# Reordering the Sync engine's transfers and widening the score buffers in a fused attention and FFN kernel

**Trace summary.** The page is one execution under the profiler, slowest core; times in us unless marked ns, Lnnn a source line. Parts: engine busy times, 40 slices in busy tenths (PEclk is TensorE's granted clock), DMA queues, the critical chain, the costliest instruction groups (busy, mean ns, idle before and its releaser), DMA issues. The chain is left out here.

```text
span 2492.9 us, 37081 instructions
## 1 busy us (share of the span) xinstructions
PE 2315.0 (93%) x13794; PEld 1282.0 (51%) x13794; DVE 1734.8 (70%) x2967; ACT 1451.7 (58%) x2820; POOL 150.0 (6%) x229
## 2 busy tenths in 40 slices
PE   8699999995999997799999999998599999999998
PEld 4444434442444443344344444432488888888886
DVE  3399999794999996799999899920445435534542
ACT  3336666573777775578777777867234433433342
POOL 0010000000000010000000100000000000000000
PEclk9769999796999999899999999979799999999999
DMA  8851100004100012210011100001501000001000
GB/s 272 286 156 41 29 29 29 29 27 116 57 29 29 29 44 72 84 57 29 29 34 27 50 10 5 6 5 53 201 26 33 9 25 34 8 25 34 8 9 9
DMA packets 81776, 130.07 MB, mean 52 GB/s; under 512 B 12480, under 2 KB 37824, under 8 KB 81616
## 3 DMA queue, kind: packets, MB, share of 16 engines
q1 hardware_dynamic: 73824, 115.01, 14.9%
q10 hardware_dynamic: 4608, 8.39, 0.9%
q0 software_dynamic: 3200, 4.75, 0.7%
HBM read 78.27 MB, written 50.40 MB: 52 GB/s over the span
## 5 line engine op out<-in xcount | busy, mean ns | idle before, releaser
L520 ACT ACTIVATE probs<-score_psum 128x512 f32<-128x512 f32 (+3 forms) x2304 | 1121.6, 567 | 501.6 <-PE score_psum L446 495.5
L542 DVE TENSOR_REDUCE chunk_max<-max_psum 128x1 f32<-128x512 f32 (+3 forms) x2176 | 1308.3, 667 | 109.7 <-PE max_psum L430 55.5
L427 PE MATMUL max_psum<-Ks,Qs 52*128 52x512 f32 (+3 forms) x2304 | 800.8, 440 | 87.3 <-DVE chunk_max L542 61.9
L446 PE MATMUL score_psum<-Qs,Ks 54*128 54x512 f32 (+3 forms) x2304 | 853.4, 456 | 4.9 <-ACT probs L520 4.2
L446 PEld LDWEIGHTS score_psum<-Qs,Ks 54*128 54x128 f32 x2304 | 390.9, 192 | 607.0 <-ACT probs L520 554.3
L463 PE MATMUL y_psum<-probs,Vs 128*32 128x512 f32 (+3 forms) x4608 | 600.2, 594 | 4.7 <-POOL probs L600 4.7
L427 PEld LDWEIGHTS max_psum<-Ks,Qs 52*128 52x128 f32 x2304 | 396.6, 195 | 167.1 <-DVE chunk_max L542 131.1
L826 PE MATMUL hid_psum<-hid_hi,w_late 128*128 128x512 f32 x1024 | 406.5, 397 | 0.0
L826 PE MATMUL hid_psum<-hid_lo,w_late 128*128 128x512 f32 x1024 | 404.5, 395 | 0.0
L974 DVE TENSOR_TENSOR hid_lo<-full_f,hid_hi 128x512 fp32r<-128x512 f32 x192 | 134.8, 702 | 270.9 <-ACT hid_hi L894 269.9
L892 ACT ACTIVATE full_f<-hid_psum,scales 128x512 f32<-128x512 f32 x128 | 88.2, 689 | 311.6 <-PE hid_psum L826 287.1
(11 more groups left out here) (63 smaller groups left out, 1022.2 us busy)
## 6 DMA issues: line engine op xcount, KB each, us to landing
parts_dram<-parts SPq DMA_DIRECT2D x32, 512.0 KB, 6.8
Qs<-parts_dram SPq DMA_DIRECT2D x192, 64.0 KB
Ks<-parts_dram SPq DMA_DIRECT2D x192, 64.0 KB, 2.5
w_stage<-ffn_w_dram SPq DMA_DIRECT2D x22, 512.0 KB, 5.4
ffn_w_copy_dram<-w_stage SPq DMA_DIRECT2D x22, 512.0 KB, 3.1
v_ones_dram<-v_ones SPq DMA_DIRECT2D x32, 256.0 KB, 5.5
Vs<-v_ones_dram SPq DMA_DIRECT2D x32, 256.0 KB, 2.8
yT_dram<-acc ACTq DMA_DIRECT2D x32, 256.0 KB, 4.0
```

The source lines that it names most:

```text
L427: mm = nc.tensor.matmul(max_psum[:, r % RINGS, at:at + w], Qs[rows, tb, slot, u * P:(u + 1) * P], Ks[rows, g % 2, c, slot, 0:w], start=Tru ...
L446: nc.tensor.matmul(score_psum[:, e % SLOTS, 0:TB - skip], Ks[rows, g % 2, s // SUB, slot, (s % SUB) * P:(s % SUB + 1) * P], Qs[rows, tb, s ...
L520: nc.scalar.activation(probs[:, e % PSLOTS, 0:TB - skip], score_psum[:, e % SLOTS, 0:TB - skip], ACT.Exp).then_inc(exp_done, 1)
L542: nc.vector.reduce_max(chunk_max[:, tb, half, slots[0]:slots[-1] + 1, u, c], max_psum[:, r % RINGS].rearrange("p (s k) -> p s k", s=len(sl ...
```

**Old kernel.**

| what | us |
|---|---|
| median of 3 runs (lowest to highest) | 2496.49 (2490.86 to 2498.46) |
| the profiled execution, its own time | 2495.03 |
| its span, first to last instruction | 2492.9 |
| PE busy | 2315.0 (93%) |
| VectorE (DVE) busy | 1734.8 (70%) |
| ScalarE (ACT) busy | 1451.7 (58%) |
| mean granted TensorE clock | 0.941 |

**Reference program.**

```python
att = einsum('bhtd,bhsd->bhts', q, k) / sqrt(D)
att = att + (alibi + causal) * slopes
y = einsum('bhts,bhsd->bhtd', softmax(att), v)
x = layernorm(x + y @ W_proj + b_proj)
h = silu((x @ w1.T) * s1) * ((x @ w2.T) * s2)
h = gelu((h @ h1.T) * t1);  h = gelu((h @ h2.T) * t2)
out = layernorm(x + (h @ w3.T) * s3)
```

**Modification.** In the loop of the Sync engine over the blocks, the store and load of the weight chunks now come ahead of `load_q`. The keys of group g + 1 are loaded during group g, one chunk after each block (the last two after block 6), for g = 1 and 2; those of groups 0 and 1 are loaded at the start as before. The loop ends one block earlier, at k = 30. The loads for the FFN (`w_proj`, `b_proj`, `s5`, `scales`, `w_early`) are issued inside the loop, at the end of block 25, and `load_rows` follows the loop. VectorE's `see_chunk` of chunk m moves from block m + 3 to block m + 4.

`max_psum` and `score_psum` become one tile `psum` of seven banks. Up to step 537 the scores use banks 4 to 6 as before. From step 538 (`alone` = 2152 in tiles) they use all seven: the first four tiles wait for the last four ring entries to leave their banks, all later ones for the exponential seven tiles earlier.

```diff
+    alone = 4 * max(n for n, ranges in enumerate(ring_at) if any(len(q) for q in ranges)) + 4
+    bank, before = [], []
+    for e in range(4 * len(steps)):
+        if e < alone + RINGS + SLOTS:
+            before.append(e - SLOTS if e < alone else e - RINGS - SLOTS)
+            bank.append(RINGS + e % SLOTS if e < alone else (len(ring) - alone + e) % RINGS if e < alone + RINGS
+                        else RINGS + (e - RINGS) % SLOTS)
+        else:
+            before.append(e - RINGS - SLOTS)
+            bank.append(bank[before[e]])
+    for e in range(alone, alone + RINGS):
+        before[e] = None
...
-        max_psum = ps("max_psum", [P, RINGS, TB], F32)
-        score_psum = ps("score_psum", [P, SLOTS, TB], F32)
+        psum = ps("psum", [P, RINGS + SLOTS, TB], F32)
...
-            for g in range(G):
-                for c in range(NT):
-                    k = NT * g + c
-                    if c == NT - 1 and g + 1 < G:
...
-                    sp.wait_ge(scores_ready, 4 * first_step[k + 1])
-                    if g + 1 < G:
-                        load_q(sp, g + 1, c)
-                    if c == NT - 1 and g + 2 < G:
-                        for kc in range(NT):
-                            load_k(sp, g + 2, kc)
-                    m = k - CHUNK_AT - 1
...
-                        sp.dma_start(w_stage[:, m % 2], dram["ffn_w"][m]).then_inc(chunk_loaded, DMA)
-
-            sp.dma_start(shared.w_proj[:], ...
+            for k in range(NTB - 1):
+                g, c = k // NT, k % NT
+                if c == NT - 1:
+                    for vc in range(NT):
+                        sp.wait_ge(pv_done, first_step[k] + SUB * (vc + 1) + PSLOTS // 4)
+                        load_v(sp, g + 1, vc)
+                sp.wait_ge(scores_ready, 4 * first_step[k + 1])
+                m = k - CHUNK_AT - 1
+                if 0 <= m < CHUNKS:
+                    sp.wait_ge(chunk_loaded, DMA * m + DMA)
+                    sp.dma_start(dram["ffn_w_copy"][m], w_stage[:, m % 2]).then_inc(chunk_stored, DMA)
+                m = k - CHUNK_AT
+                if 0 <= m < CHUNKS:
+                    if m >= 2:
+                        sp.wait_ge(seen_step, m)
+                        sp.wait_ge(chunk_stored, DMA * (m - 1))
+                    sp.dma_start(w_stage[:, m % 2], dram["ffn_w"][m]).then_inc(chunk_loaded, DMA)
+                if g + 1 < G:
+                    load_q(sp, g + 1, c)
+                if 1 <= g < G - 1 and c < NT - 1:
+                    load_k(sp, g + 1, c)
+                    if c == NT - 2:
+                        load_k(sp, g + 1, NT - 1)
+                if k == CHUNK_AT + CHUNKS + 1:
+                    sp.dma_start(shared.w_proj[:], ...
+                    (b_proj, s5, scales)
+                    sp.wait_ge(chunk_stored, DMA * CHUNKS)
+                    w_early = shared.w_early
+                    sp.dma_start(w_early[:], ...
 
             sp.wait_ge(y_stored[0], DMA * (NT * (G - 1) // 2 + 1) + 1)
             load_rows(sp, dram, shared, 0)
...
+            def bank_turn(e):
+                return e - before.index(None)
...
-                pe.wait_ge(exp_done, e + 1)
-                nc.tensor.matmul(score_psum[:, e % SLOTS, 0:TB - skip],
+                if before[e] is None:
+                    pe.wait_ge(ring_free, NRING + 1 + bank_turn(e))
+                else:
+                    pe.wait_ge(exp_done, before[e] + 1 + SLOTS)
+                nc.tensor.matmul(psum[:, bank[e], 0:TB - skip],
...
-                m = NT * g + tb - CHUNK_AT - 1
+                m = NT * g + tb - CHUNK_AT - 2
                 if s == SUB - 1 and 0 <= m < CHUNKS:
                     see_chunk(m)
```

More of the change, by code:

```diff
@@ L29 @@
 TB = 512
+RINGS = 4
+SLOTS = 3
 DMA = 16
@@ L261, in plan @@
     assert r == len(ring)
-    return steps, first_step, ring, ring_at
+    alone = 4 * max(n for n, ranges in enumerate(ring_at) if any(len(q) for q in ranges)) + 4
[10 more added lines that the diff above has]
+        before[e] = None
+    return steps, first_step, ring, ring_at, bank, before
 def attention(nc, dram, T, C, H, F, shared):
@@ L272, in attention @@
     ROWS = QK_ROWS + 2
-    steps, first_step, ring, ring_at = plan(NT, SUB, G)
+    steps, first_step, ring, ring_at, bank, before = plan(NT, SUB, G)
     NSTEP, NRING, NTB = len(steps), len(ring), G * NT
-    RINGS = 4
-    SLOTS = 3
     PSLOTS = 12
@@ L330, in attention @@
         CHUNK_AT = 2
[L331 removed]
+        assert CHUNK_AT + CHUNKS + 1 < NTB - 1
         def load_q(sp, g, c):
@@ L391, in _ @@
[L391 to L396, removed]
@@ L397, in _ @@
-            sp.dma_start(w_early[:], dram["ffn_w_copy"][0:w_early.shape[1]].rearrange("n p f -> p n f")
-                         ).then_inc(shared.early_loaded, DMA)
+            for k in range(NTB - 1):
[22 more added lines that the diff above has]
+                if k == CHUNK_AT + CHUNKS + 1:
+                    sp.dma_start(shared.w_proj[:], dram["w_proj"].rearrange("(k p) n -> p k n", p=P)
+                                 ).then_inc(shared.early_loaded, DMA)
+                    for rows, name in ((shared.b_proj, "b_proj"), (shared.s5, "s5")):
+                        sp.dma_start(rows[:], dram[name].rearrange("p (a c) -> p a c", a=2)).then_inc(shared.early_loaded, DMA)
+                    sp.dma_start(shared.scales[:], dram["scales"]).then_inc(shared.early_loaded, DMA)
+                    sp.wait_ge(chunk_stored, DMA * CHUNKS)
+                    w_early = shared.w_early
+                    sp.dma_start(w_early[:], dram["ffn_w_copy"][0:w_early.shape[1]].rearrange("n p f -> p n f")
+                                 ).then_inc(shared.early_loaded, DMA)
@@ L426, in ring_entry @@
                     at = n * (TB // len(slots))
[L427 removed]
+                    mm = nc.tensor.matmul(psum[:, r % RINGS, at:at + w], Qs[rows, tb, slot, u * P:(u + 1) * P],
                                           Ks[rows, g % 2, c, slot, 0:w], start=True, stop=not diag)
                     for part in range(2 if diag else 0):
[L430 removed]
+                        mm = nc.tensor.matmul(psum[:, r % RINGS, at + w - P + HALF * part:at + w],
                                               mask_rows[all_rows, part], mask_cols[all_rows, part, HALF * part:P],
@@ L519, in _ @@
                     act.wait_ge(scores_ready, e + 1)
-                    nc.scalar.activation(probs[:, e % PSLOTS, 0:TB - skip], score_psum[:, e % SLOTS, 0:TB - skip],
+                    nc.scalar.activation(probs[:, e % PSLOTS, 0:TB - skip], psum[:, bank[e], 0:TB - skip],
                                          ACT.Exp).then_inc(exp_done, 1)
```

17 lines of the change are left out of this document (3 added, 14 removed).

**Forecast.** Bound: TensorE mostly busy, with holes from late weight chunks and the FFN transition, and the order of waits pacing steps without look ahead. 62 + 26 + 7 = 95 us off 2495.0 gives 2400 us; range 2378 to 2426.

**Outcome.** Change in run time: -4.7%.

| | before | after |
|---|---|---|
| median of 4 runs each, us (lowest to highest) | 2497.47 (2490.86 to 2498.88) | 2379.11 (2375.03 to 2384.70) |
| profiled execution, its own time and its span, us | 2495.03, 2492.9 | 2375.58, 2373.6 |
| mean granted TensorE clock | 0.941 | 0.966 |

The ratio is 0.9533, with a 95% interval of 0.9503 to 0.9562: the change takes 118 us away. The forecast was 2400, given bounds of its own of 2388 to 2412 with a chance of 0.57, and 2378 to 2426 as the whole range.

What follows compares the result with a forecast made beforehand.

Steps and rivals of the forecast that it cites:

- The stalls: VectorE's waits for weight chunks in blocks 8, 16 and 24 would go: 62 us saved, bounds 55 and 65.
- the count by pairs of blocks: Stall saving counted store to store over blocks 8 and 9, 16 and 17, 24 and 25: 64.5 us.
- The transition: Between attention and FFN: early FFN loads and `load_rows` in the last block let TensorE start 26 us earlier.
- What is late next is the last store of sums: At attention's end: store issued at 1736.13 lands after 4.0 us, barrier 0.5, so TensorE starts at 1740.6.
- The rule on the fit of a DMA: Last 256 KB store: about 2.0 us plus bytes over 436 GB/s, estimating 2.6 us landing and a 27 us gain.
- the median of the earlier trace rows: Landing of the last store of sums: 4.0 us by the median of 32, kept over the rule's estimate.
- The banks: Steps without look ahead: seven banks end ScalarE's waits, 2.10 us a step against 2.375, 7 us saved.
- The turn and its gap stay: After the last maxima the clock stays low through 1664 as before, so only 26 full steps gain 0.27 each.
- the clock does not fall after the maxima: Rival: first scores on free banks fill the gap behind the turn, 16 us more gained, 2384; chance 0.25.
- The clock stayed low to the end: Rival: 1.2 GHz to the attention's end, 26 steps at 3.63 us, 33 us lost, 2440; chance 0.09.
- `w_early` is in nobody's way: Rival: `w_early` delays a maxima row transfer in block 26 by up to 13.3 us, 2413; chance 0.04.
- The slower case: Rival: attention without its stalls runs more at 1.2 GHz, slower past 245 us more, say 2505; chance 0.04.

Runs made afterwards that it cites:

- chunks last: Changed kernel with the chunk's store and load moved back behind query rows and the block's keys; 2382.03 us, ratio 0.9552.
- keys in one row: Changed kernel with the 48 key loads back in one burst at a group's end, behind chunk and query rows; 2384.09 us, ratio 0.957.
- five or seven banks: Seven is the changed kernel's count; five is the changed kernel with two more banks than three after the maxima: 2378.09 us, ratio 0.9545.
- three banks: Changed kernel with its scores left on three banks to the end, all else kept; 2411.37 us, ratio 0.9657.
- FFN loads alone: Kernel before with only the FFN loads moved to block 25's end and `load_rows` into the last block; 2467.22 us, ratio 0.989.
- look later alone: Kernel before with only VectorE's look at the weight chunk moved one block later; 2473.15 us, ratio 0.9913.
- keys spread alone: Kernel before with only the key loads spread, one chunk a block, still ahead of the weight chunk; 2473.46 us, ratio 0.9926.
- chunks first alone: Kernel before with only the chunk's store and load put ahead of query rows and the 48 keys; 2477.01 us, ratio 0.9938.
- unread work: Three-bank variant of the changed kernel plus 32 matmuls copying scores of steps 538 to 545 into free banks, never read; 2398.62 us, ratio 0.9612.
- banks alone: Kernel before with only the seven banks added, Sync order and look as before; 2470.92 us, ratio 0.9904.
- look early: Changed kernel with VectorE's look at the chunk back one block earlier, in the next block's fourth step; 2394.01 us, ratio 0.9588.

**Why the prediction came out as it did.**

**The stalls: right in mechanism and size.** 63.9 us against 62, within the bounds of 55 to 65; the count by pairs of blocks, 64.5, was the nearer one. Of the 63.9, some 2.5 may be the difference of long and short: without any wait blocks 8 + 9 took 31.0 in the two long profiles and 28.5 in most short ones. What the prediction told as three edits with one sum is not a sum. Alone, the look later leaves 44 us of the 64 in the three pairs, chunks first 46, and keys spread 18 there and 29 in blocks 10 to 23 beside them. With the look later either of the others suffices (chunks last and keys in one row stand within 5 us of the changed kernel, about as wide as their intervals), and without it the other two leave waits of 2.9 and 4.4 us that cost 9.5. The three expectations that gave each edit alone 38 to 46 us missed by 21 to 25.

**The transition: the moves right, what is late next wrong, the number by luck.** 25.85 us against 26. Both moves were needed; the 3 MB are worth 9.5. The step that failed is "What is late next is the last store of sums". Its 4.0 us and the barrier's 0.5 make 4.5, and 4.59 came, but the store landed after 2.0 us, and with that the prediction's own sum gives 28. What was late next is GpSimd's drain, which starts just ahead of its last mask, 1.83 us before the store, takes 5.98 us in all fourteen kernels, and is followed by TensorE after 0.44. So it is in all eight kernels in which both moves stand: the store lands after 2.03 to 2.04 us, and the gap is 4.58 in each. A faster store would have gained nothing more. This is the order in the traces; no run moves the drain itself.

The rule on the fit of a DMA (the Trainium skill, DMA: Bandwidth & Descriptors, Anatomy of one DMA), made for DMAs that GpSimd issues, gave an estimate of 2.6 us for this store. The trace has 2.0: the rule was the better guide to the landing than the median of the earlier trace rows, and neither named what the gap is made of.

**The banks: the mechanism right, the size wrong.** The step that failed is "The turn and its gap stay, so I leave the clock as it was: ... 26 x 0.27 = 7 us". Blocks 30 and 31 gained 23.3. Two things were in it.

The pace. The step went from 2.375 to 1.96 us, not to 2.10. The 4.21 us are eight exponentials in a row, with the tail of the last; 27 in a row take 13.67, so 19 more take 9.46, 0.50 each, and eight without a tail 3.98. The weight loads of TensorE wait for ScalarE's exponentials in each step, so ScalarE does set the pace, only its pace is shorter. It is close: by the earlier trace rows TensorE's own work is 1.87 a step, and from 1592 to 1632 both engines are busy 40.00 of 40 us. That makes 26 x 0.415 = 10.8 us.

The clock. The low stretch shrank from 30.5 to 6.5 us, 24 us less at 1 - 1.96/3.63 = 0.46 each: 11 us. The two together are 22 of the 23. The prediction had this as a rival, "the clock does not fall after the maxima", at 2384, with a chance of 0.25. Its place was right; its total of 23 us (16 for the clock, 7 for the pace) came as 11 and 10.8, which is luck in the parts. Its mechanism was not quite right: the clock does fall at the turn, to 0.71 in the four us around it, and is back at 1.00 from 1572 on. It falls once more where block 31 begins and TensorE waits 1.9 us for the copy of the sums:

```profile
PE y_psum L484 <- ACT acc L530: 1.9, 1, 1.9
...
1580.00:1584.00 4.00, 2.65 (x15) 0.65 (x19) 0.00 (x0) 3.53 (x8) 0.00 (x0) 0.84 0.38 135
1584.00:1588.00 4.00, 4.00 (x24) 1.28 (x16) 0.00 (x0) 2.94 (x7) 0.00 (x0) 0.73 0.28 103
```

That fall, too, is over within the next stretch: 3.4 low us here, 3.4 at the turn.

What brings it back is only partly known. Low us in the last 109, by banks and by the length of blocks 6 and 7, some 1000 us earlier:

| | long profiles | short profiles |
|---|---|---|
| three banks | 30.5 in all four (before, three banks, FFN loads alone, look later alone) | 24.0 (keys spread alone), 13.1 (chunks first alone), 17.4 (unread work) |
| five or seven banks | 6.5 in both (banks alone, look early) | 4.4 to 10.9 in five |

Within either column more banks have fewer low us. Among the long profiles the kernel before and the banks alone differ by nothing but the banks: there the 24 us are the banks'. But with three banks the low us also go with long and short in all seven profiles, so it is not a rule of the bank count alone, and what the two stretches have in common stays open.

**The other rivals.** The clock stayed low to the end in no kernel. `w_early` is in nobody's way: no wait for maxima rows, blocks 26 to 29 at 181.7 against 180.2. That is because no row transfer fell into its 12 us; the rival's own case, the two side by side, did not come up. The slower case, more time at 1.2 GHz, did not come either: the mean clock rose from 0.941 to 0.966.

**Not foreseen: blocks 6 and 7.** They take 174.4 us in the kernel before and 167.2 in the changed one, although nothing of theirs was changed. Over all profiles the two blocks have two lengths. Without relation to the edits, 174.2 to 174.5 came in six (long: before, banks alone, three banks, FFN loads alone, look later alone, look early) and 165.1 to 167.2 in the other eight (short). The stretch from 455 to 505 us shows it, first in the changed kernel, then with the look early (columns as above):

```profile
455.00:505.00 50.00, 47.92 (x365) 24.12 (x361) 43.59 (x85) 29.16 (x61) 5.90 (x10) 0.90 0.15 42
```

```profile
455.00:505.00 50.00, 49.94 (x321) 25.76 (x319) 37.04 (x71) 24.34 (x51) 4.79 (x8) 0.66 0.13 37
```

One has 365 matmuls at a clock of 0.90, the other 321 at 0.66, with TensorE busier. The runs of the changed kernel also lie in two clumps, 2375.0 and 2375.6, 2382.6 and 2384.7. So the 7 us in the two profiles are not shown to be the change's; its three parts make 113 us, against the 95 of the forecast, and without these 7 the time would lie 8 us inside the range instead of 1.

**What to carry to other kernels.**

When a small instruction waits for a transfer at the head of an in-order engine, count the whole queue ahead of that transfer, and give the look a block of room before reordering the queue: here an order that was late by itself became harmless once the look came a block later, and each edit alone kept two thirds of the stall. Where two engines hand tiles to each other, take the pace of the one that will bound from starts that follow each other without a wait, not from the length of a short group. When a wait ahead of a barrier is taken away, follow every engine to the barrier, not only the one that waited last: here a drain that nobody had looked at took the store's place. And ask of each stretch at the low clock what it is worth at the high one: a few more buffers can be worth as much through the clock as through the pace.

**What the runs showed of the hardware beyond that.**

A busy TensorE can stay at 1.2 GHz: in the kernel before it was busy 30.1 of the 30.7 us from 1636.9 to 1667.6, all of them at 0.50, on the same scores and `weigh` that run at 1.00 with five or seven banks.

A wait costs more than its length. Waits of 15.4 and 18.2 us (the look later alone) made their pairs of blocks 17.9 to 20.4 us longer (blocks 8 + 9, against the 31.0 and 28.5 without a wait) and 24.1 us longer (blocks 16 + 17), and 31.9 us of short waits (keys spread) cost 46.

GpSimd's drain at the end of its program takes 5.98 us in all fourteen kernels, against 0.47 for the Sync engine, 0.49 for TensorE and 0.73 for VectorE in the changed kernel.

The eight 128 KB loads of `load_rows` kept VectorE waiting for 9.6 us behind the last issue, beside a single store of 256 KB, while each issue takes only 0.53 to 0.7 us: a group of such loads is priced by its landing.
